# A decoder block's mixer: VectorE's residual moved ahead of a read-out, TensorE's mixed values moved ahead of the norm sums

### Which function is being tuned?

```python
# mixer, x is (4, 1024, 256); H = 32 heads, N = 32 states, DH = 16, DI = 512
proj = einsum('btd,od->bto', x, W_in)                 # gate, value_raw, params
value = silu(dw_bias + causal_conv4(value_raw, dw_weight))
dt = clip(softplus(params[..., 0] + dt_bias), 1e-4, 0.1)
kd = 0.5 * sigmoid(params[..., 1]);  A = exp(A_log)
bc = einsum('bti,oi->bto', value, W_bc).reshape(B, T, H, 4, N)
bc = bc / (sqrt(sum(bc * bc, axis=-1, keepdims=True)) + 1e-8)
Bz, Bx, Cz, Cx = bc[..., 0, :], bc[..., 1, :], bc[..., 2, :], bc[..., 3, :]
def step(z, s):                                       # scanned over the 1024 tokens
    S = 1 / (1 + dt * kd + dt * dt * A)
    z = S * (z - dt * A * s + dt * (Bz outer u));  s = s + dt * z + dt * (Bx outer u)
    return z, s, Cz @ z + Cx @ s                      # u is value, by heads
y = (y + skip * value) * silu(gate)
x = x + einsum('bti,oi->bto', y, W_out)               # the mixer's residual
```

### What was edited?

On VectorE, `residual(u - 1)` runs ahead of `read_out(u, 1)` where it ran behind it. On TensorE, in quarters 2 to 4 (`gp > 0`), `mixed_values` runs ahead of the second half of the sums where it ran behind them; in quarter 1 the order stays.

```diff
                     next_states(u, gp)
+                    if gp > 0:
+                        mixed_values(u, gp)
                     if more:
                         summed(un, gn, 1)
-                    mixed_values(u, gp)
+                    if gp == 0:
+                        mixed_values(u, gp)
             outputs(NU - 1)
...
                 ends(u)
                 inputs(u, 1)
-                read_out(u, 1)
                 if u > 0:
                     residual(u - 1)
+                read_out(u, 1)
                 inputs(u, 2)
```

### What did one profiled run look like?

The page is one execution under the profiler, slowest core; times in us unless marked ns, Lnnn a source line. Parts: engine busy times, 40 slices in busy tenths (PEclk is TensorE's granted clock), DMA queues, the critical chain, the costliest instruction groups (busy, mean ns, idle before and its releaser), DMA issues. The chain is left out here.

```text
span 2970.0 us, 89036 instructions
## 1 busy us (share of the span) xinstructions
PE 2720.3 (92%) x37280; PEld 2098.7 (71%) x37280; DVE 2011.5 (68%) x6617; ACT 1008.4 (34%) x2109; POOL 286.7 (10%) x227
## 2 busy tenths in 40 slices
PE   7955999998999998999999999688979999999998
PEld 3434877887887887888788877433336667888887
DVE  7648999998999998999999999555556000111111
ACT  4633333433332343333333333133333212333332
POOL 0000000000000000000000000000000741443434
PEclk9977999999999999999999999789989999999999
DMA  8873444254334425433442443300016233777776
GB/s 279 233 208 98 103 113 119 58 133 106 85 93 120 112 58 133 107 95 82 126 118 75 105 110 87 101 1 1 1 32 265 98 115 105 204 200 197 200 192 184
DMA packets 254961, 360.31 MB, mean 121 GB/s; under 512 B 73211, under 2 KB 177676, under 8 KB 243852
## 3 DMA queue, kind: packets, MB, share of 16 engines
q1 hardware_dynamic: 232140, 329.86, 39.7%
q0 software_dynamic: 22464, 25.31, 4.0%
HBM read 265.15 MB, written 93.55 MB: 121 GB/s over the span
## 5 line engine op out<-in xcount | busy, mean ns | idle before, releaser
L679 PE MATMUL ring<-valt,wbc 128*128 128x256 f32 x4096 | 940.1, 386 | 29.2 <-DMA valt<-valt_scratch 28.5
L679 PEld LDWEIGHTS ring<-valt,wbc 128*128 128x128 f32 x4096 | 774.0, 193 | 138.6 <-issue 31.6
L842 ACT COPY bc<-ring 128x512 f32<-128x512 f32 x256 | 150.0, 586 | 960.8 <-PE ring L679 960.8
L2179 DVE TENSOR_SCALAR f_yr<-fp_y,f_meta 128x256 f32<-128x256 f32 x124 | 54.3, 479 | 420.9 <-PE fp_y L2002 420.9
L1004 DVE TENSOR_TENSOR uu<-phi,coef 128x64 f32<-128x64 f32 x1748 | 314.4, 224 | 4.9 <-issue 0.2
L1010 DVE TENSOR_TENSOR phi<-phi,uu 128x64 f32<-128x64 f32 x1748 | 314.1, 224 | 0.1
L2002 PE MATMUL fp_y<-f_w,f_hT 128*128 128x256 f32 x992 | 230.7, 386 | 7.9
L2070 ACT ACTIVATE f_hT<-fp_h,f_b 128x256 f32<-128x256 f32 x248 | 117.4, 473 | 325.7 <-PE fp_h L1993 325.7
L1883 POOL DMA_INDIRECT out_dram<-f_yr,f_meta x124 | 192.5, 1553 | 351.0 <-DVE f_yr L2179 289.5
L1993 PE MATMUL fp_h<-f_xrt,f_w 128*128 128x256 f32 x992 | 224.3, 380 | 0.9 <-ACT f_xrt L2059 0.9
L1870 POOL COPY f_xn<-f_gk 128x32 f32<-128x32 f32 x3 | 0.7, 243 | 2297.7 <-DVE f_rowid L2167 2294.6
(11 more groups left out here) (230 smaller groups left out, 3897.6 us busy)
## 6 DMA issues: line engine op xcount, KB each, us to landing
f_w<-in_W_dram SPq DMA_DIRECT2D x128, 512.0 KB, 4.5
coef<-par_scratch SPq DMA_DIRECT2D x128, 256.0 KB, 5.9
fb<-fac_scratch SPq DMA_DIRECT2D x256, 128.0 KB, 3.0
fc<-fac_scratch SPq DMA_DIRECT2D x256, 128.0 KB
xg_scratch<-f_fill SPq DMA_DIRECT2D x16, 1032.0 KB, 16.9
f_xr<-xg_scratch SPq DMA_DIRECT2D x64, 258.0 KB, 4.7
vtok_scratch<-p_vtok SPq DMA_DIRECT2D x32, 512.0 KB, 7.9
dub<-vtok_scratch SPq DMA_DIRECT2D x16, 1024.0 KB, 6.6
```

What stands on the lines that cost most here:

```text
L679: mm = pe.matmul(ring[:, p % 2, v * UT:(v + 1) * UT], wbc[:, k, g, first + v, :], valt[:, u % 2, k, :], start=(k == 0), stop=(k == 3))
L842: nc.scalar.copy(bc[:, gp, first:first + 2, i // 2, :], o).then_inc(bc_ready, 1)
```

### What were the times without the change?

| what | value |
|---|---|
| median of three runs | 2966.95 us (2965.31 to 2973.88) |
| the profiled execution, its span | 2971.86 us, 2970.0 us |
| busy in the span: TensorE matmuls, VectorE, ScalarE | 92%, 68%, 34% |
| mean granted TensorE clock, as a share of full speed | 0.964 |
| output products begin, in the unit shown and in the next | 1014.62 us, 1117.93 us |
| the first matmul pair of `mixed_states` (L732), quarter 1, quarter 2 | 1.22 us, 0.70 us |
| its last 128 matmuls (L742), quarter 1, quarter 2 | 3.64 us, 2.13 us |
| VectorE waits ahead of `inputs` (L1074), all of the mixer | 37.6 us in 16 waits, and 17.4 us in 14 waits for `fb` |

### What was predicted before the run?

The prediction took TensorE and VectorE to bound each other in a ring in the mixer; about 15 us from the norms plus 1 to 2 us from the mixed values gave 2950 us, range 2928 to 2966 us.

### Faster or slower?

Faster: a run takes 0.64% less time than it did.

The kernel after takes 2948.93 us (median of five runs, 2945.40 to 2950.72); the kernel before, run beside it, takes 2971.62 us (2965.31 to 2975.59). The ratio is 0.9936, with a 95% interval of 0.9920 to 0.9952: about 0.6% faster. The profiled executions are 2971.86 us (span 2970.0) and 2950.72 us (span 2948.9), so the two traces have 21.1 us to explain.

What follows compares the result with a forecast made beforehand.

Steps and rivals of the forecast that it cites:

- The residual's input, the output product, is done long before VectorE reads it, and a residual moved up would end ahead of TensorE's need: Mixer: output product ends at 1018.24 us, residual starts at 1026.74; moved up, it should end near 1021, before TensorE's 1024.6.
- The end moves only by what VectorE stops waiting: Mixer: VectorE's own work is unchanged; what TensorE gains beyond VectorE's shorter waits goes into waiting for the next unit's inputs.
- VectorE's wait for the norms goes, about 15 us: Mixer: TensorE's sums come some 5 us earlier, so VectorE's 2.46 us wait in the unit shown goes; about 15 us off.
- The wait for the factors' way through DRAM ahead of quarter 4 stays: Mixer, VectorE: its 2.33 us wait stays, since that way starts at VectorE's own multiply at 1040.20 us.
- TensorE's half-speed stretch behind its wait for the residual goes, and its clock may fall instead where it waits for the next unit's first inputs: Mixer, TensorE: quarter 1's 1.22 and 3.64 us, against 0.70 and 2.13 in quarter 2, go; the clock may fall later.
- Mixed values ahead of the sums bring 1 to 2 us, in the last unit: Mixer, TensorE: they fill 0.48 us waits for the squares, 29.0 us in all, but only 1 to 2 us count.
- The last unit was given no gain from the residual: Last unit of the mixer: the prediction counted only 1 to 2 us there, from the mixed values.
- VectorE's waits for the factors ahead of quarter 3 were left out of the sum: Mixer, VectorE: the prediction gave these waits no term; of the factors it named only a 2.33 us wait, which stays.
- room for 37: Mixer, VectorE's wait for the norms: up to 2.46 us x 15 = 37 us if every unit waits as the one shown.
- its main term: Mixer: VectorE's waits for the norms, 14.9 us in 10 waits, go; about 15 us off the time.

### Why was the prediction right, and where it was not?

**The main cause.** VectorE's list of instructions, with the waits in it, sets the length of a unit. TensorE may write its PSUM tile again only when VectorE has done the residual; with the residual behind a read-out TensorE waited for it, 33.2 us in all, its sums came late, and VectorE waited for the norms that are formed from them, 14.9 us in all. The moved residual takes TensorE's wait away, and VectorE's falls to 4.1 us. With the residual moved alone the kernel took 2947.0 us beside 2965.7 for the kernel before, about the gain of the whole change (2948.9 beside 2971.6 us); with the mixed values moved alone it took 2964.7 us, no change clear of the noise. That VectorE sets the time was measured by itself: 18.9 us more work for VectorE made the changed kernel 15.8 us slower, while 13.6 us of added turning on TensorE made it no slower (2942.6 us). In that last execution TensorE was busy 16.4 us longer than in the one with the residual moved alone, at nearly the same granted clock (0.970 and 0.968), and the span was no longer (2940.4 and 2943.3 us).

The busy time of matmuls and of VectorE could not have told this. Between the first and the 15th residual before the change, 408 to 1847 us, TensorE's matmuls are busy 1361.5 us and VectorE 1362.8 us of 1439 us, about 95% each. The Trainium skill ("Perfetto Trace Analysis", Identifying the Most-Contended Engine) takes the engine with the highest occupancy as the one to optimize, but says that matmul busy time is not a good measure of how close TensorE is to roofline, and judges TensorE by MFU (matmul work done as a share of the peak) or by the busy share of its weight loads. The trace agrees: the weight loads are busy 1159.9 us of the 1439, 81%, less than VectorE's 95%, and VectorE was the engine whose added work lengthened the kernel.

**Steps that held.**
- *The residual's input, the output product, is done long before VectorE reads it, and a residual moved up would end ahead of TensorE's need.* In the unit shown it ended at 1014.73 us and TensorE came at 1018.25 us. All of TensorE's 33.2 us of waits for it went.
- *The end moves only by what VectorE stops waiting.* TensorE lost 54.5 us of waits for the residual and the squares and got 40.8 us of others from VectorE, while the span fell by 21.1 us. VectorE's waits for the norms and the factors fell by 18.1 us, and those in the last unit by 4.8 us.
- *VectorE's wait for the norms goes, about 15 us.* Most of it went: it fell by 10.8 us, from 14.9 to 4.1 (with the residual alone, to 2.4). Of the 4.1 us, 3.8 are one wait in one unit, in which TensorE itself stood still for 2.95 us with no releaser in the profile.
- *The wait for the factors' way through DRAM ahead of quarter 4 stays.* It is 2.37 us against 2.33 in the unit shown.
- *TensorE's half-speed stretch behind its wait for the residual goes, and its clock may fall instead where it waits for the next unit's first inputs.* The granted clock, by stretches, is in the column before the DMA share. Before, over a stretch ahead of the wait for the residual, one behind it, and a later one:

```profile
1014.00:1024.00 10.00, 10.00 (x168) 8.48 (x168) 9.86 (x22) 1.47 (x4) 0.00 (x0) 1.00 0.94 235
1027.00:1033.00 6.00, 5.52 (x132) 4.57 (x132) 5.46 (x12) 0.00 (x0) 0.00 (x0) 0.50 0.90 223
1034.00:1054.00 20.00, 19.52 (x359) 16.74 (x359) 15.13 (x28) 9.46 (x24) 0.00 (x0) 1.00 0.30 80
```

and after, at the moved residual's place, behind a wait for the mask, and behind the wait for the next unit's inputs:

```profile
1018.00:1026.00 8.00, 7.64 (x236) 6.27 (x224) 7.39 (x13) 1.97 (x4) 0.00 (x0) 1.00 0.82 199
1028.00:1032.00 4.00, 3.74 (x44) 3.38 (x45) 4.00 (x9) 0.51 (x2) 0.00 (x0) 0.61 0.76 182
...
1101.00:1107.00 6.00, 5.79 (x30) 5.25 (x31) 6.00 (x11) 2.14 (x4) 0.00 (x0) 1.00 0.70 214
```

In these units half clock stood behind the wait for the residual and is gone there; it comes back behind a wait for the mask, and not behind the wait for the next unit's inputs, where it was forecast and where the clock shown is 1.00. Over the span the mean is 0.964 before and 0.962 after, and TensorE is busy 2720.3 us in both. The Trainium skill ("TensorE: Matmul & The Clock Gate", Part 1: The HAM clock gate) has two states of this clock gate, 1.2 and 2.4 GHz. The trace agrees with 0.50 and 1.00; the stretch of 0.61 is a mean, 1.00 in its first 0.8 us and 0.50 from 1029.8 us on.

**Steps that failed.**
- *Mixed values ahead of the sums bring 1 to 2 us, in the last unit.* Moved alone they changed the time by a ratio of 0.9997 (0.9984 to 1.0009), and in the last unit they could bring nothing: its quarters 2 to 4 have no sums left, so the order is the same. In the other units TensorE's 22.8 us less of waiting for the squares came back as 22.8 us more of waiting for VectorE.
- *The last unit was given no gain from the residual.* It gained about 5 us, and the residual brought it: VectorE's waits there for TensorE to close `yp`, for the residual's input and for the masks' inputs are 10.8, 5.3 and 5.3 us before, 10.0, 3.9 and 3.2 us with the residual moved alone, and 10.7, 5.3 and 5.2 us with the mixed values moved alone. The likely reason is that VectorE has no transition matrices to do there while TensorE is late; that was not tried by itself.
- *VectorE's waits for the factors ahead of quarter 3 were left out of the sum.* They fell from 17.4 to 10.1 us in the two traces, a third of the difference of the spans. Other executions had 11.7 us with the residual in its old place, and 8.2, 5.3 and 7.1 us with it in the new one, so at least part is scatter. Part may belong to the change: in the units that have a residual, single waits of over 2 us stand only in the two executions with the residual in its old place (3.3, 3.0, 3.0 and 2.7, 2.4 us), while with it in the new place the longest in four executions is 1.4 us. What made them was not found, and this stays open.

The forecast of about 15 us from the norms, with room for 37, and 1 to 2 us from the mixed values thus had its main term too large (10.8 us), counted 1 to 2 us that did not come, and lacked about 5 us of the last unit and 7.3 us of the factors. These misses cancel in part, and the kernel before took 2971.6 us beside the changed one where the forecast started from 2967.0. So the mechanism was right in the main, but that 2948.9 us came within about 1 us of the 2950 forecast is luck.

### What carries over to other kernels?

When two engines are equally busy, look at which one's waits the end is made of: here a removed wait counted only as far as the engine whose list sets the length of a unit stopped waiting, and most of what the other engine gained came back as new waits. Settle it by giving each engine a little more work in turn; the one whose added work appears in the time is the limit, as long as the clock is alike in the runs that are compared. And read a chain of waits all the way round: here a small operation placed one read-out too late held up TensorE, whose late sums then held up the very engine that had been late.

### What was not expected of the hardware?

- A longer wait did not always bring the lower clock. After the change TensorE waited 1.48 us, did 0.65 us of mask products, and then eight transposes took 1.98 us, in a stretch with a granted clock of 0.61; behind a wait of 1.85 us in the same trace eight such transposes took 1.23 us at 1.00. What made the difference was not tried.
- Busy sums of short VectorE instructions moved, and the instructions came no faster. The group of the transition matrices' products fell from 314.4 us (224 ns each) before:

```profile
L1004 DVE TENSOR_TENSOR uu<-phi,coef 128x64 f32<-128x64 f32 x1748 | 314.4, 224 | 4.9 <-issue 0.2
```

to 305.7 us (214 ns) after:

```profile
L1007 DVE TENSOR_TENSOR uu<-phi,coef 128x64 f32<-128x64 f32 x1748 | 305.7, 214 | 4.9 <-issue 0.2
```

With the group that adds these products in (L1010 before, L1013 after), which fell from 314.1 to 304.8 us, that is 18 us, nearly as much as the kernel gained, but the steps shown came no faster. Thirteen steps on the timeline before, first and last start:

```profile
1060.25 0.36 DVE L1004 TENSOR_TENSOR uu<-phi,coef 128x64 f32<-128x64 f32 x2
...
1067.29 0.36 DVE L1004 TENSOR_TENSOR uu<-phi,coef 128x64 f32<-128x64 f32 x2
```

and after:

```profile
1051.82 0.36 DVE L1007 TENSOR_TENSOR uu<-phi,coef 128x64 f32<-128x64 f32 x2
...
1058.86 0.34 DVE L1007 TENSOR_TENSOR uu<-phi,coef 128x64 f32<-128x64 f32 x2
```

It is 7.04 us in both, 0.54 us for a step of two pairs of instructions that last about 0.35 us each: they overlap, so their lengths add up to more than they occupy, and VectorE's busy time as a whole is the same, 2011.5 and 2012.3 us.
